# The last routed layer: order of GpSimd's second product, shape of the rank products, place of the second half's routing

## The edit

GpSimd's second product of the last attention step waits until the routing of the first half is through (`gap`), and the weight parts of the experts are split in another order. The ranks are two products over all 32 columns instead of 14 over 8 columns, with four more VectorE links for the counts and the beginnings of the tiles. The second half is turned and routed ahead of slot 0, and its marks, ranks, bases, places and experts stand at slots 1, 3, 4, 5 and 6. The layer norm of the first half follows the loop.

```diff
--- before.py
+++ after.py
@@ -279,7 +279,7 @@
 
     ORDER = [(0, 0), (0, 1), (0, 2), (1, 0), (1, 1), (0, 3), (1, 2), (1, 3)]
 
-    REST = 4
+    UPPER_AT = {(0, 2): (0, 1), (0, 3): (1, 4), (1, 0): (4, 5), (1, 2): (5, 6)}
 
     biased3 = aug[:, :, PAIRS3:2 * PAIRS3, :].rearrange("p a g c -> p a (g c)")
 
@@ -338,7 +338,8 @@
     before_me, after_n, rank_of, slot_of = (tables[:, a:b] for a, b in ((0, P), (P, P + 32), (P + 32, P + 96), (P + 96, P + 96 + 8 * NS)))
     row_id = tables[:, 2 * P + 96:2 * P + 97]
     small = aw[1][:, :, :].rearrange("p a n -> p (a n)")
-    number, base, spot = small[:, 0:8], small[:, 8:16], small[:, 16:24].rearrange("p (k t) -> p k t", k=2)
+    begun = small[:, 336:368].rearrange("p (t e) -> p t e", e=8)
+    number, base, counts, spot = small[:, 0:8], small[:, 336:344], small[:, 8:16], small[:, 16:24].rearrange("p (k t) -> p k t", k=2)
     at32 = small[:, 40:72].rearrange("p (t e) -> p t e", e=8)
     many = small[:, 72:104].rearrange("p (e n) -> p e n", n=4)
     parts3 = small[:, 104:120].rearrange("p (i k t) -> p i k t", i=STEPS, k=2)
@@ -743,9 +744,8 @@
                     sort(1, n - 8)
                 if NS + 7 <= n < NS + 7 + TPI:
                     gather(0, n - NS - 7)
-                if n == NS + 13:
-                    inverse_std(s, 0)
                 select(n)
+            inverse_std(s, 0)
             for t in range(TPI):
                 gather(1, t)
             inverse_std(s, 1)
@@ -818,6 +818,8 @@
                 if l == "a3":
 
                     for u in range(4):
+                        if i == STEPS - 1 and u == 1:
+                            pool.wait_ge(sems["f3"]["gap"], 1)
                         pool.wait_ge(*W(s, "rec", i, 4, u + 1))
                         h = OWN3 if u == 3 else 0
                         if not h:
@@ -829,8 +831,8 @@
                             .then_inc(s["p_done"], 1)
                     if i == 0:
                         pool.wait_ge(*W(s, "last_p", i, 1, 1))
-                        lower_part(l, 0)
-                        lower_part(l, 1)
+                        for n in range(3):
+                            lower_part(l, n)
                     else:
                         for t in range(TPI):
                             sort(0, t)
@@ -847,7 +849,6 @@
                     inverse_std(s, i)
                 if i == STEPS - 2 and l == "a3":
                     pool.wait_ge(*W(s, "x_done", i, TPI, TPI))
-                    lower_part(l, 2)
                     lower_part(l, 3)
 
     @block.scalar
@@ -1230,9 +1231,8 @@
                     if more:
                         upper_parts(i + 1, (2 * u, 2 * u + 1))
 
-                    n = 4 * (i - STEPS + 2) + u - 2
-                    if 0 <= n < len(SPLIT["a3"]):
-                        split_upper("a3", n, n + 1)
+                    if (i, u) in UPPER_AT:
+                        split_upper("a3", *UPPER_AT[i, u])
                 if not more:
                     act.wait_ge(sems["f3"]["b_loaded"], 32)
                     act.copy(bias_rows[0], stage3[:, 0:4 * I3]).then_inc(sems["f3"]["b_upper"], 1)
@@ -1281,11 +1281,10 @@
                     act.wait_ge(s[f"y_stored{n % 4}"], 16 * (n // 4))
                 act.copy(y3[:, n % 4, :], bank[4][:, P:2 * P]).then_inc(s["y_evac"], 1)
 
+            take_xT(s, 1)
             for n in range(2):
                 slot_upper(n)
             for m in range(SLOTS + 2):
-                if m == 0:
-                    take_xT(s, 1)
                 if m < SLOTS:
                     first_half(m)
                 if m + 2 < SLOTS:
@@ -1296,7 +1295,7 @@
                     silu(m - 1)
                 if m < SLOTS:
                     z_upper(m)
-                if m == 3:
+                if m == 0:
                     router_tanh(1)
                 if m >= 2:
                     result(m - 2)
@@ -1832,14 +1831,8 @@
             s = sems["f3"]
             pe.wait_ge(*of("hot", i + 1))
             both, ones = rt[:, 6, :, :].rearrange("p t e -> p (t e)"), ones_r[:, :].bitcast(F32)
-            for t in range(TPI):
-                to = bank[5][:, 32 + 8 * t:40 + 8 * t]
-                for b in range(t):
-                    pe.matmul(to, ones, both[:, 8 * b:8 * b + 8], start=(b == 0), stop=False)
-                pe.matmul(to, before_me, both[:, 8 * t:8 * t + 8], start=(t == 0), stop=True)
-            for t in range(TPI):
-                ins = pe.matmul(bank[5][:, 64:72], ones, both[:, 8 * t:8 * t + 8], start=(t == 0), stop=(t == TPI - 1))
-            ins.then_inc(s["rank_full"], 1)
+            pe.matmul(bank[5][:, 32:64], before_me, both, start=True, stop=True)
+            pe.matmul(bank[5][:, 64:96], ones, both, start=True, stop=True).then_inc(s["rank_full"], 1)
 
         def attn3():
             s = sems["a3"]
@@ -2017,6 +2010,9 @@
                                     W3[:, bass.ds(e + f * E3, 1), :].rearrange("p a h -> p (a h)"), start=False, stop=(f == 1))
                 ins.then_inc(s["y_full"], 1)
 
+            pe.wait_ge(*of("index", 1))
+            turn_x(s, 1)
+            logits3(1)
             choose(0)
             for n in range(2):
                 turn_slot(n)
@@ -2025,16 +2021,11 @@
                     first(m)
                 if m + 2 < SLOTS:
                     turn_slot(m + 2)
-                if m == 0:
-                    pe.wait_ge(*of("index", 1))
-                    turn_x(s, 1)
-                if m == 1:
-                    logits3(1)
                 if m >= 2:
                     turn_o(m - 2)
                 if 1 <= m <= SLOTS:
                     gate(m - 1)
-                if m == 5:
+                if m == 3:
                     ranks3(1)
                 if m + 1 < SLOTS:
                     choose(m + 1)
@@ -2500,8 +2491,8 @@
         def bases(i):
 
             dve.wait_ge(*of("rank_full", i + 1))
-            counts = bank[5][:, 64:72].rearrange("p (e a) -> p e a", a=1).broadcast_to([P, 8, 4])
-            place_link(dve.tensor_tensor(many, counts, after_n.rearrange("p (e n) -> p e n", n=4), ALU.is_gt))
+            place_link(dve.tensor_reduce(counts, bank[5][:, 64:96].rearrange("p (t e) -> p e t", e=8), AX.X, ALU.add))
+            place_link(dve.tensor_tensor(many, counts.rearrange("p (e a) -> p e a", a=1).broadcast_to([P, 8, 4]), after_n.rearrange("p (e n) -> p e n", n=4), ALU.is_gt))
             place_link(dve.tensor_reduce(number, many, AX.X, ALU.add))
             t64 = wide[:, 0:64].rearrange("p (e n) -> p e n", n=8)
             place_link(dve.tensor_tensor(t64, number.rearrange("p (a n) -> p a n", a=1).broadcast_to([P, 8, 8]),
@@ -2510,8 +2501,9 @@
 
         def places(i):
 
-            place_link(dve.tensor_tensor(at32, bank[5][:, 32:64].rearrange("p (t e) -> p t e", e=8),
-                                   base.rearrange("p (a e) -> p a e", a=1).broadcast_to([P, TPI, 8]), ALU.add))
+            for t in range(1, TPI):
+                place_link(dve.tensor_tensor(begun[:, t, :], begun[:, t - 1, :], bank[5][:, 56 + 8 * t:64 + 8 * t], ALU.add))
+            place_link(dve.tensor_tensor(at32, bank[5][:, 32:64].rearrange("p (t e) -> p t e", e=8), begun, ALU.add))
             for k, hot in enumerate((2, 4)):
                 place_link(dve.tensor_tensor(rt[:, 5, :, :], rt[:, hot, :, :], at32, ALU.mult))
                 place_link(dve.tensor_reduce(spot[:, k, :], rt[:, 5, :, :], AX.X, ALU.add))
@@ -2646,6 +2638,8 @@
                                 .then_inc(s["summed"], 1)
                         dve.wait_ge(*of("summed", 2 * TPI * i + 2 * (2 * h + k + 1)))
 
+            route(s, 1, bank[5], bgate3, 0)
+            route(s, 1, bank[5], bgate3, 1)
             for n in range(2):
                 slot_lower(n)
             for m in range(SLOTS + 2):
@@ -2653,22 +2647,22 @@
                     product(m)
                 if m + 2 < SLOTS:
                     slot_lower(m + 2)
-                if m in (2, 3):
-                    route(s, 1, bank[5], bgate3, m - 2)
                 if 1 <= m <= SLOTS:
                     gated(m - 1)
-                if m == 4:
+                if m == 1:
                     marks(1)
                 if m < SLOTS:
                     z_lower(m)
+                if m == 4:
+                    bases(1)
+                if m == 5:
+                    places(1)
                 if m == 6:
-                    bases(1)
-                    places(1)
-                if m == 7:
                     experts(1)
                 if m == NS + 8:
                     combine(0)
-                    layer_norm(s, 0)
+            layer_norm(s, 0)
+            dve.wait_ge(*W(s, "x_done", 0, TPI, TPI))
             combine(1)
             layer_norm(s, 1)
 
```

## What the kernel has to compute

```python
def _L3_attn_ref(x, ...):           # 8 heads of 16
    scores = einsum('bngh,bmgh->bnmg', q, k) / sqrt(D)
    return einsum('bnmg,bmgh->bngh', softmax(scores, -1), v)

def _L3_ffn_ref(x, ...):            # 8 experts, 2 for each token
    topv, topi = top_k(x @ Wgate + bgate, 2)
    combine = sum(one_hot(topi, E) * softmax(topv)[..., None], axis=-2)
    z = (x @ W1[e] + b1[e]) * (x @ W2[e] + b2[e])
    g = z @ Wg[e] + bg[e]
    o = g * sigmoid(g) * (z @ Wl[e] + bl[e])
    return sum over e of combine[e] * (o @ W3[e] + b3[e])

x = layernorm(x + L3_attn(x)); x = layernorm(x + L3_ffn(x))
```

## The kernel as it stood

| | |
|---|---|
| time, median of 3 (lowest, highest) | 779.57 us (778.51, 810.43) |
| profiled execution, own time | 775.5 us |
| its span on the slowest core (core 3) | 773.7 us (cores 761.2 to 773.7) |
| PE / DVE / ACT / POOL busy | 82% / 57% / 49% / 37% |
| granted clock of TensorE, core 3 | 0.884 |
| chain that ended last | PE 65%, DVE 14%, ACT 6%, issue 6%, POOL 3%, DMA 2% |
| first products (L1970) on the chain, slots 9 to 19 | start 660.10 to 697.06 us |

### Its profile

The page is one execution under the profiler, slowest core; times in us unless marked ns, Lnnn a source line. Parts: engine busy times, 40 slices in busy tenths (PEclk is TensorE's granted clock), DMA queues, the critical chain, the costliest instruction groups (busy, mean ns, idle before and its releaser), DMA issues.

```text
span 773.7 us, 11299 instructions; the slowest of 8 cores (761.2 to 773.7 us)
## 1 busy us (share of the span) xinstructions
PE 633.1 (82%) x3766; PEld 459.4 (59%) x3766; DVE 442.1 (57%) x895; ACT 379.0 (49%) x704; POOL 282.9 (37%) x255
## 2 busy tenths in 40 slices
PE   4799889997899978687999999496746198999780
PEld 3566547876566534454776677263644198998770
DVE  6887635152588521477658566798985253333422
ACT  4577776352587552644555457473531042444230
POOL 4156631101000011464672674147764602424104
PEclk9999979999599795979999999799867598999895
DMA  2221500000000053000000000840000200211011
GB/s 63 70 87 29 122 2 1 1 0 1 1 3 3 2 164 75 1 0 2 0 1 0 1 1 0 257 133 1 1 4 4 75 11 25 67 42 39 12 34 42
DMA packets 36665, 26.61 MB, mean 34 GB/s; under 512 B 4801, under 2 KB 34802, under 8 KB 36610
## 3 DMA queue, kind: packets, MB, share of 16 engines
q1 hardware_dynamic: 35586, 23.79, 11.1%
q0 software_dynamic: 1024, 2.10, 0.9%
HBM read 20.25 MB, written 5.51 MB: 33 GB/s over the span
## 4 chain that ended last, share of the span: by engine, by line
PE 65%; DVE 14%; ACT 6%; issue 6%; POOL 3%; DMA 2%; SPq 0%; POOLq 0%; another core or an unknown queue 0%; DVEq 0%; ACTq 0%
PE banks L1500 10%; PE banks L1994 6%; PE banks L1533 6%; PE banks L1780 5%; PE banks L1410 5%; PE banks L1357 4%; PE banks L1369 3%; PE banks L1393 3%; PE banks L1970 3%; PE banks L1879 2%; DVE max L2555 2%; PE banks L2016 2%; ACT early L912 2%; DVE mid L2557 1%; POOL sorted L715 1%
## 5 line engine op out<-in xcount | busy, mean ns | idle before, releaser
L2155 DVE TENSOR_REDUCE neg_max<-banks 128x4 f32<-128x1024 f32 x64 | 78.3, 1224 | 31.3 <-PE banks L1369 21.4
L817 POOL TENSOR_TENSOR early<-early 128x512 f32<-128x512 f32 (+1 forms) x48 | 71.4, 1511 | 53.1 <-DVE early L2412 30.8
L1500 PE MATMUL banks<-xTr,early_r 128*128 128x512 f32 (+1 forms) x304 | 80.5, 409 | 4.8 <-DVE early L2412 4.8
L1500 PEld LDWEIGHTS banks<-xTr,early_r 128*128 128x128 f32 (+1 forms) x304 | 54.9, 186 | 24.1 <-DVE early L2412 5.2
L912 ACT ACTIVATE early<-banks 128x1024 f32<-128x1024 f32 x64 | 64.9, 1014 | 5.8 <-PE banks L1393 5.3
L2419 DVE TENSOR_TENSOR early_r<-early,wg_upper 128x512 fp32r<-128x512 f32 (+2 forms) x52 | 44.1, 855 | 35.4 <-ACT wg_upper L1148 35.4
L1357 PE MATMUL banks<-xT,aug 128*128 128x256 f32 x192 | 55.7, 419 | 2.5 <-DVE early L2132 1.3
L1369 PE MATMUL banks<-k_p,q_p 64*128 64x256 f32 (+1 forms) x256 | 35.9, 361 | 13.2 <-DVE neg_max L2155 10.1
L687 POOL TENSOR_TENSOR rstd<-mv,epsc 128x2 f32<-128x2 f32 x8 | 1.7, 215 | 115.2 <-DVE mv L2184 115.2
L1369 PEld LDWEIGHTS banks<-k_p,q_p 64*128 64x128 f32 (+1 forms) x256 | 21.8, 208 | 35.5 <-issue 17.5
L1533 PE MATMUL banks<-early_r,w_upper 128*128 128x512 f32 x128 | 41.7, 400 | 0.1
(11 more groups left out here) (302 smaller groups left out, 1637.6 us busy)
## 6 DMA issues: line engine op xcount, KB each, us to landing
early<-in_L_ffn_h_wT SPq DMA_DIRECT2D x8, 256.0 KB, 3.0
early<-in_L_ffn_W SPq DMA_DIRECT2D x2, 1024.0 KB, 8.8
early<-in_L_ffn_Wg SPq DMA_DIRECT2D x2, 1024.0 KB, 14.4
early<-in_L_ffn_Wl SPq DMA_DIRECT2D x2, 1024.0 KB, 13.4
sorted<-max SPq DMA_DIRECT2D x2, 960.0 KB, 8.0
aug<-sorted SPq DMA_DIRECT2D x6, 320.0 KB, 3.6
result<-mid SPq DMA_DIRECT2D x30, 64.0 KB, 1.5
mid<-in_L_ffn_Wg SPq DMA_DIRECT2D x1, 1408.0 KB, 10.0
```

Source lines behind the costliest of these rows:

```text
L817: pool.tensor_tensor(h, h, share2[0:n, j % 2, :], op=ALU.mult).then_inc(s["scaled"], 1)
L1500: ins = pe.matmul(to, w[a], x[:, b, :], start=(k == 0), stop=(k == 2))
L2155: dve.tensor_reduce(neg_max[:, g % 2, :, 2 * pair:2 * pair + 2].rearrange("p q b -> p b q"), banks[:, 2:4, :].rearrange("p b (q n) -> p b ...
```

## Timing with the edit

Run time went down by 3.1%.

The changed kernel takes 754.41 us (median of 4 runs, 751.46 to 757.24) against 778.51 us (median of 3, 777.36 to 779.57); the ratio is 0.969, with a 95% interval from 0.964 to 0.974. It is faster by over 2%, as forecast, and lies inside the range. One execution of the kernel before took 810.43 us, and the times and ratios from here on leave out such slow ones, in which the cores of one die show a lower granted clock than the others.

A forecast was written before the change was run, and what follows sets the result against it. A serial chain was taken to bound the last attention step, and TensorE the 30 expert slots at about 3.7 us each. Gains of 9 - 1 + 6 + 4.5 = 18.5 us gave 761 us, range 753 to 770.

The forecast's parts named there:

- the list of places of the first half: Last attention step: earlier routing, no wait at the ranks and shorter VectorE links make the list ready about 9 us earlier.
- slots 5 to 9: Expert loop: 23.6 us against 14.8 undisturbed; cheap ranks and links spread over three slots should recover 6 of 8.8 us.
- the layer norm moved out of the loop: First half's norm holds the loop from 720.44 to 724.44 us; at the end it fits under the last stores, -4, perhaps -5 us.
- The routing ahead of slot 0: Second half's turning, logits and routing start slot 0 roughly 3 us later, against 2 us less TensorE work: +1 us.
- the hold: Last attention step: with GpSimd's second product held back, the first half's routing should end 5 us earlier.
- the order of the weight parts: Last attention step: the extra weight part ahead of the layer norm delays that by 1 to 2 us.
- all five: First half's routing: five VectorE operations stretched beside GpSimd's product, 2.27 us against 0.19 alone, about 9 us.
- The ranks ahead of the sums: Last attention step: two wide products under 1 us remove the last sum's 4.6 us wait; four more VectorE links give back 0.7.
- The rival: Before slot 0: GpSimd's selections stretch the second routing, slot 0 starts 6 us late, links cost as before; about 772 us.

## Afterwards

### Why the prediction was nearly right, and where it missed

The time fell by 24.1 us, from 778.51 to 754.41, where 18.5 us were forecast. From the last attention step to the end the trace shows 22.8 us, gained in three places: the list of places of the first half comes 9.8 us earlier, as its routing meets fewer of GpSimd's products and its ranks no longer hold up the sums (9 forecast); slots 5 to 9 of the expert loop take 8.8 us less, as the second half's ranks are cheap and its list is ready before GpSimd waits for it (6 forecast); and the layer norm moved out of the loop gives 5.9 us (4.5 forecast). The routing ahead of slot 0 costs 1.2 us (1 forecast). These three misses go the same way, so the time came out near the lower end of the range.

**The routing beside GpSimd's product: the hold right, the order of the weight parts wrong in sign.** It was forecast that small VectorE operations are stretched while GpSimd's product runs, that holding the second product back ends the routing 5 us sooner, and that a weight part more ahead of the layer norm delays that by 1 to 2 us. Counted from GpSimd's last product of the first attention step, the routing now ends 6.5 us sooner (median of the cores: 31.5 us against 38.1). It takes 4.8 us instead of 11.6. With the hold alone taken out it takes 8.7 us, and the stretch from that product to the same of the next step grew from 46.2 to 50.0 us, so the hold is worth 3.9 us of the routing. The other 2.9 us are not the hold: that run and the kernel before both lack it. In the traces GpSimd begins its products 4.2 us earlier (median of the cores): the weight part of 4.5 us that was moved ahead of the layer norm now fills a wait for it, in which GpSimd had stood idle (3.95 us on the slowest core before). So without the hold three two-input operations of the routing are stretched by products, where before it was four by products and one (0.72 us on the slowest core) by the weight part. The prediction counted all five as stretched by products. The order of the weight parts was a gain; the cost that was booked for it shows as 0.3 us in the start of the routing (1.4 on three of the eight cores). This is read from traces; no run changed that order alone. The Trainium skill, page "SBUF — State Buffer", section "Who interferes with whom", has it that a VectorE instruction with two SBUF inputs contends with a GpSimd instruction that reads SBUF, and not with one that only writes it. By that rule the trace agrees: such an operation took 2.27 us beside GpSimd's product and 0.19 us beside its memset.

**The ranks ahead of the sums: right.** Forecast was that the 4.6 us which the last sums wait behind the 14 small products go, against 0.7 us for more VectorE links, and that two wide products take under 1 us. These took 1.1 us and end before the exponentials, so the wait fell to 0.05 us. With the small products put back the stretch in the attention grew by 4.2 us, and the links gave 1.0 us back.

**The second half routed ahead of slot 0: right, +1.2 us for +1.** Slot 0 starts 3.9 us later behind the first scatter, and slots 0 to 5 take 2.7 us less. The rival, that GpSimd's selections stretch this routing, did not come about, in part by the timing: the selections are through 0.7 us after the routing begins, and only one operation with two SBUF inputs lies beside them. Timeline of the kernel after; L739 are the selections:

```profile
597.45 4.67 POOL L739 TENSOR_SCALAR mid_r<-aw 128x128 fp32r<-128x128 f32 x8 [1.25 <-DVE xres L2099]
...
601.43 0.19 DVE L2356 TENSOR_TENSOR rt<-banks,early 128x32 f32<-128x32 f32 x1 [4.08 <-PE banks L1827]
...
601.88 0.19 DVE L2345 TENSOR_TENSOR rt<-rt,rs 128x32 f32<-128x32 f32 x1
...
604.11 0.16 DVE L2365 TENSOR_TENSOR rs<-rs 128x4 f32<-128x4 f32 x1
604.19 0.28 DVE L2610 TENSOR_TENSOR mid_r<-banks,mid_r 128x128 fp32r<-128x128 f32 x1
```

The two-input operation at 601.88 us, beside the last selections (until 602.12), takes 0.19 us, and the whole routing 2.8 us, on this core and on each of the other seven. The selections read SBUF. By that rule of the Trainium skill (page "SBUF — State Buffer", section "Who interferes with whom") the operation should have been held. The measurement decides, though it is one operation on each core.

**Slots 5 to 9: wrong in cause and size.** The step that failed is that cheap ranks and links spread over three slots "should recover 6 of these 8.8 us". All 8.8 came back. The prediction took the loss for the ranks and VectorE's links (the small operations that make the list) standing together in one or two slots. The ranks do cost 4.2 us (the small products put back, at slot 3). But the links in one slot cost at most 1.2 us, and the rest was GpSimd: the scatter of the second half stands ahead of slot 8's selection matrix in its program, waits there for the list, and holds the selection back, for which TensorE waits. With the list alone made late again, slots 5 to 9 took 19.8 us instead of 14.8; with the scatter then moved behind two more selections, 16.0; and with that move alone in the old kernel, 19.8 instead of 22.0 to 23.6.

**The layer norm: right in mechanism, too small.** 4.5 us were forecast from the 4.0 us on the chain and a little clock; slots 23 to 26 gained 5.9, and with the norm put back they lost 6.3. The slower clock behind the pause is worth about 2 us rather than 0.5: with the norm put back the step from slot 25 to 26 takes 5.1 to 5.6 us and 3.7 without it, and the granted clock is 0.50 (1.2 GHz) in the 4 us behind the norm.

Four parts undone one at a time (the hold, the wide rank products, the layer norm behind the loop, the early list) lengthen the stretches by 3.8, 7.7 (4.2 - 1.0 in the attention, 4.5 in the slots), 6.3 and 5.0 us, 22.8 together, as much as the two traces differ by. The gain from the order of the weight parts (2.9) and the cost ahead of slot 0 (1.2) are not in it, so this is agreement of size and not a closed account. The whole times of these four kernels are longer than the changed kernel's by 5 to 10 us, but they were taken on another occasion, and their ratios are known to half a per cent or worse: without the hold, for one, the cores reach the attention step 3.1 us later, where the program is the same. So the stretches carry these verdicts.

### What to carry to other kernels

Before a loss in a loop is put down to the engine that did more work there, read the helper engines' programs at that place: an engine that waits in order for one thing holds back all that stands behind it, and the chain may show the result as "issue" on the engine that waits. A small serial chain of two-input VectorE operations is worth keeping clear of GpSimd's products: here holding one product back made the chain 3.9 us shorter, and letting GpSimd begin earlier 2.9 us. Work that waits for other engines, such as the layer norm here, can go under a wait that is there anyway; the pause taken out of TensorE's loop gave back about 2 us of slower clock besides its own 4.0.

### What the runs showed of the hardware that was not expected

- The clock fell behind the 14 rank products of 8 columns, though the trace has TensorE busy in all of the time: with them put back at slot 3 it was 1.00 in the 3.1 us of the products and 0.68 in the 5.3 us behind them, and in the kernel before, at slot 5, 0.51 in the 3.2 us behind them. The loss around them (4.2 us) is more than their own length.
- GpSimd's selections beside the second half's routing did not stretch a VectorE operation with two SBUF inputs: it took 0.19 us on each of the eight cores.
- The operation that the prediction took as undisturbed (0.19 us at 560.35 in the kernel before) ran beside a GpSimd instruction too, a memset, which did not stretch it. Its line, from the timeline of the kernel before:

```profile
560.19 1.08 POOL L807 MEMSET aug<- 128x1152 f32 x1
```
